# Relative attention: all projections ahead of the distance products, and two sets of four PSUM banks for the products

## The chip, the cores and the metric

One core of a Trainium2 chip runs one program that computes two transformer layers. The metric is the device time of one execution in microseconds (us). The engines are TensorE (PE; its weight loads are PEld), VectorE (DVE), ScalarE (ACT), GpSimd (POOL) and SyncE (SP), which here only issues DMAs.

## The reference

The change lies in one of six blocks, a self-attention with a bias by relative distance. 32 sequences of 64 rows go in, 128 features, 16 heads of 8 features:

```python
q = split_heads(lin(x, Wq, bq))
k = split_heads(lin(x, Wk, bk))
v = split_heads(lin(x, Wv, bv))
idx = r[None, :] - r[:, None] + (MAX_LEN - 1)
rel = rel_emb[idx]
qk = jnp.einsum('bhld,bhrd->bhlr', q, k) / np.sqrt(HEAD_DIM)
qk = qk + jnp.einsum('bhld,lrd->bhlr', q, rel)
att = jax.nn.softmax(qk, axis=-1)
out = jnp.einsum('bhlr,bhrd->bhld', att, v)
return lin(out.transpose(0, 2, 1, 3).reshape(B, L, D_MODEL), Wo, bo)
```

`x` is the layer-normalised input; the block's output is added to it.

## The kernel before

The 2048 rows are 16 tiles of 128 rows (two sequences each), in four groups of four tiles. `stage_relative` writes one instruction list per engine by hand; each engine runs its list in order, and semaphores hold it where it waits. Nothing is reordered by a scheduler.

**Projections, by group.** DVE normalises four tiles into `xn` (`rows_norm`, L2411). PE transposes them (`turn_rows`, L2218), ACT copies them to `XnT` (`rows_out`, L2345), PE multiplies by the weights of Q (L2225), K (L2226) and V (`group`, L2235). ACT takes Q and K out with their biases (L2351, L2353), DVE takes V out into `Vbd` (`values`, L2400).

**Distance products, by tile.** `distances(t)` (L2248) multiplies the tile's queries by 96 distances for each head. The result fills four PSUM banks (`psZ`), one for each of four groups of heads: 16 matmuls, which the trace records as 32. ACT copies banks 0 and 2 to SBUF (`zcopy`, L2335), DVE banks 1 and 3 (L2393), into one of eight slots of `Z`. A slot is written again eight tiles later, once its store has landed (semaphores `st0` to `st7`).

**The way through HBM.** SP stores a tile of `Z` (768 KB, L2149) to a scratch tensor, and loads it again with a step that shifts each row by its own number (four DMAs of 128 KB, L2159), into one of four buffers of `S2`. Each load waits for the store of its tile. SP's order is: store 0, store 1, store 2, load 0, store 3, load 1, store 4, load 2, store 5, load 3, stores 6 to 15, loads 4 to 15. A load from tile 4 on also waits until the scores of four tiles earlier have taken their bias (`biased`, `added`).

**Scores, by tile.** `score(t)` adds the loaded bias into PSUM (L2258) and the products of Q and K (L2265). DVE adds the other half of the bias (L2435), takes the maximum (L2437) and subtracts it (L2440), ACT exponentiates (L2374), PE transposes (`turn`, L2278) and multiplies by V (`mix`, L2288), then comes the output projection (L2298, L2304). POOL makes the masked keys `RK` (L2188).

PE's order before is: the transposes of group 0; then for each group its projections, the transposes of the next group, the distance products of its four tiles; then the scores. `distances(t)` writes bank i again once bank i of tile t-1 has been copied (`zo0` to `zo3`).

PSUM has eight banks of 128 x 512 f32, which the kernel names `psS[0]` and `psS[1]` (two banks each, "scores" in the profile), `psT` (two, "probsT"), `psO` and `psM` (one each, both "mixed").

Of the kernel before, what the change touches and what calls it, by code (L numbers as in the profile page):

```python
# [12 lines left out]
ACT = mybir.ActivationFunctionType  # L13
# [11 lines left out]
P = 128  # L25
TILES = B * S // P
# [292 lines left out]
class Attention:  # L319
# [69 lines left out]
    bias = None  # L389
# [1725 lines left out]
def stage_relative(K):  # L2115

    nc, w, row = K.nc, K.w, K.row
    SPAN, SLOTS5, AHEAD = 96, 8, 4
# [4 lines left out]
    with ExitStack() as st:  # L2123
# [4 lines left out]
        GT, GROUPS = 4, TILES // 4  # L2128
# [9 lines left out]
        m, mv, rstd = K.n5  # L2138
        xn = sb("xn", [P, 2, GT, D])
        psV = [K.psT[:, 0:512], K.psT[:, 512:1024]]  # L2140
        psZ = [K.psS[i // 2][:, (i % 2) * 512:(i % 2) * 512 + 4 * SPAN] for i in range(4)]

        with nc.Block() as block:
            @block.sync
# [61 lines left out]
            def _(pe):  # L2206
# [5 lines left out]

                def turn_rows(g):

                    pe.wait_ge(m["normed"], g + 1)
                    wait(pe, s["kout"], g)
                    for i in range(GT):
                        last = pe.transpose(K.psM[:, i * P:(i + 1) * P], xn[:, g % 2, i, :], K.ident)  # L2218
                    last.then_inc(m["turned"], 1)

                def group(g):
                    cols = slice(g * GT * P, (g + 1) * GT * P)
                    pe.wait_ge(m["copied"], g + 1)
                    wait(pe, s["qout"], g)
                    pe.matmul(K.psO[:, :], w("WqT"), K.XnT[:, cols], start=True, stop=True).then_inc(s["q"], 1)  # L2225
                    pe.matmul(K.psM[:, :], w("WkT"), K.XnT[:, cols], start=True, stop=True).then_inc(s["k"], 1)  # L2226
                    wait(pe, s["vout"], g - 1)
                    if g == 1:
                        pe.wait_ge(s["biasout"], 1)
                    wv = w("WvT").rearrange("p (c h d) -> p c h d", c=PAIRS, h=2)  # L2230
                    for i in range(GT):
                        for b in range(TB):
                            for hh in range(2):
                                lo = (g * GT + i) * P + 64 * b
                                last = pe.matmul(psV[g % 2][64 * hh:64 * hh + 64, i * P + 64 * b:i * P + 64 * b + 64],  # L2235
                                                 K.XnT[:, lo:lo + 64], wv[:, :, hh, :], start=True, stop=True)
                                if (i, b) == (GT - 1, TB - 1):
                                    last.then_inc(s["v"], 1)

                def distances(t):  # L2240

                    pe.wait_ge(s["qout"], t // GT + 1)
                    for i in range(4):
                        rows = slice(32 * i, 32 * i + 32)
                        wait(pe, s[f"zo{i}"], t)
                        for c in range(4):
                            lo = 32 - 32 * (c % 2)
                            last = pe.matmul(psZ[i][32 * c:32 * c + 32, :], QT[rows, t * P + 32 * c:t * P + 32 * c + 32],  # L2248
                                             relz[rows, lo:lo + SPAN, :].rearrange("p j h -> p (j h)"), start=True, stop=True)
                        last.then_inc(s[f"zr{i}"], 1)  # L2250

# [53 lines left out]

                biases()
                turn_rows(0)
                for g in range(GROUPS):
                    group(g)
                    if g == 0:  # L2310
                        pe.wait_ge(s["rel"], 1)
                    if g + 1 < GROUPS:
                        turn_rows(g + 1)
                    for t in range(g * GT, (g + 1) * GT):
                        distances(t)
                for i in range(4):
                    pe.wait_ge(s[f"zo{i}"], TILES)
                score(0)
                pe.wait_ge(s["const"], 3)
                pe.wait_ge(s["qout"], GROUPS)  # L2320
                pe.wait_ge(s["kout"], GROUPS)
                pe.wait_ge(s["vout"], GROUPS)
                for t in range(TILES + 2):
                    score(t + 1)
                    mix(t - 1)
# [4 lines left out]
            @block.scalar  # L2330
            def _(act):
                def zcopy(t, i):
                    act.wait_ge(s[f"zr{i}"], t + 1)
                    wait(act, s[f"st{t % SLOTS5}"], 16 * (t // SLOTS5))
                    act.copy(Z[:, t % SLOTS5, i, :, :], psZ[i].rearrange("p (j h) -> p j h", h=4)).then_inc(  # L2335
                        s[f"zo{i}"], 1)

                act.wait_ge(s["biasT"], 1)
                act.copy(bvb[:, :], psV[1][:, 0:P]).then_inc(s["biasc"], 1)

                def rows_out(g):
                    if g >= GROUPS:
                        return
                    act.wait_ge(m["turned"], g + 1)
                    act.copy(K.XnT[:, g * GT * P:(g + 1) * GT * P], K.psM[:, :]).then_inc(m["copied"], 1)  # L2345

                rows_out(0)
                for g in range(GROUPS):
                    cols = slice(g * GT * P, (g + 1) * GT * P)
                    act.wait_ge(s["q"], g + 1)  # L2350
                    act.activation(QT[:, cols], K.psO[:, :], ACT.Identity, bias=w("bq1")).then_inc(s["qout"], 1)  # L2351
                    act.wait_ge(s["k"], g + 1)
                    act.activation(KT[:, cols], K.psM[:, :], ACT.Identity, bias=w("bk1")).then_inc(s["kout"], 1)  # L2353
                    rows_out(g + 1)
                    for t in range(g * GT, (g + 1) * GT):
                        zcopy(t, 0)
                        zcopy(t, 2)

                def tcopy(t):
                    if not 0 <= t < TILES:  # L2360
                        return
                    for half in range(2):
                        act.wait_ge(s["turned"], 2 * t + half + 1)
                        wait(act, s["mixed"], t - 1)
                        act.copy(PT[:, t % 2, half * 512:(half + 1) * 512], K.psT[:, half * 512:(half + 1) * 512]).then_inc(
                            s["tcopied"], 1)

                def exp(t):
                    if t >= TILES:
# [12 lines left out]

                for t in range(TILES + 2):
                    tcopy(t - 1)
                    exp(t)
                    outT(t - 2)

            @block.vector
            def _(dve):
                def zcopy(t, i):  # L2390
                    dve.wait_ge(s[f"zr{i}"], t + 1)
                    wait(dve, s[f"st{t % SLOTS5}"], 16 * (t // SLOTS5))
                    dve.tensor_copy(Z[:, t % SLOTS5, i, :, :], psZ[i].rearrange("p (j h) -> p j h", h=4)).then_inc(  # L2393
                        s[f"zo{i}"], 1)

                def values(g):
# [17 lines left out]

                rows_norm(0)
                K.next_stats(dve, GROUPS - 1, None)
                dve.wait_ge(s["biasT"], 2)
                dve.tensor_tensor(boe[:, :], psV[1][:, P:2 * P], row("bo1"), ALU.add).then_inc(s["biasout"], 1)
                for g in range(GROUPS):
                    rows_norm(g + 1)  # L2420
                    values(g)
                    for t in range(g * GT, (g + 1) * GT):
                        zcopy(t, 1)
                        zcopy(t, 3)

                def shift(t):
                    if t >= TILES:
# [762 lines left out]
```

## Time and profile before

| | us |
|---|---|
| median of 3 runs | 1049.34 (1047.14 to 1051.15) |
| the profiled execution | 1048.41 |
| its span | 1046.6 |
| PE busy in the span | 951.4 (91%) |
| DVE, ACT, POOL busy | 645.6, 518.7, 458.5 |
| this stage, from its first matmul to the first of the next | 704.24 to 826.38 |

Times in the rows are us from the span's start, durations of one instruction in ns. A granted clock of 1.00 is TensorE at 2.4 GHz, 0.50 at 1.2 GHz. A row of the timeline merges neighbours of one kind (x32 is 32 records); in brackets stands how long the engine had been idle ahead of it, and what released it. The share of DMA is the mean busy share of 16 DMA engines.

### The profile page before, as it was taken

The numbers are of one execution on the slowest core, as the hardware profiler recorded it, in microseconds if no ns is written. First come the engines' busy times: TensorE is split into PE (matmuls) and PEld (weight loads), VectorE is DVE, ScalarE is ACT, GpSimd is POOL, SyncE is SP. The second block draws the span as 40 slices with busy tenths as digits, with TensorE's granted clock in tenths as the row PEclk, the third lists the DMA queues.
The fourth block names the chain that finished last, engine by engine and source line by source line (L and its number), as shares of the span: only waits on it lengthen the run. The fifth ranks groups of instructions, "written<-read, shape, count | busy, mean of one in ns | idle before, by whom it ended". The sixth has DMA issues, their size and how long they took to land. (4 is left out here: it accounts for less than half of the span.)

```text
span 1046.6 us, 26820 instructions
## 1 busy us (share of the span) xinstructions
PE 951.4 (91%) x10835; PEld 723.0 (69%) x10835; DVE 645.6 (62%) x1312; ACT 518.7 (50%) x1071; POOL 458.5 (44%) x505
## 2 busy tenths in 40 slices
PE   6999999999778878999999999989899788799993
PEld 5788888888556667888887666664365456668772
DVE  4555665556536648667788788855699576712334
ACT  3655555555335336666666566645455447242221
POOL 2322332433222536667768343413244375365343
PEclk9999999999899879999999999989999799699997
DMA  9300070000000010000000000006942100112326
GB/s 297 133 1 1 2 203 2 2 1 2 1 1 1 1 41 2 3 2 2 3 2 3 1 2 3 2 3 215 388 124 82 34 11 3 41 45 73 94 95 184
DMA packets 46490, 55.05 MB, mean 53 GB/s; under 512 B 4416, under 2 KB 38720, under 8 KB 45856
## 3 DMA queue, kind: packets, MB, share of 16 engines
q1 hardware_dynamic: 44384, 49.07, 14.9%
q0 software_dynamic: 1984, 4.26, 1.2%
q8 instruction: 88, 1.44, 0.6%
q14 instruction: 34, 0.28, 0.1%
HBM read 30.13 MB, written 23.19 MB: 51 GB/s over the span
## 5 line engine op out<-in xcount | busy, mean ns | idle before, releaser
L595 POOL TENSOR_TENSOR c_P<-c_P,c_rl 128x1024 f32<-128x1024 f32 x32 | 60.7, 1896 | 130.5 <-DVE c_rl L816 130.5
L1831 ACT COPY e_PT<-probsT 128x512 f32<-128x512 f32 x128 | 68.9, 591 | 82.7 <-PE probsT L1664 82.6
L683 PEld LDWEIGHTS mixed<-c_xs,c_AQ 128*128 128x128 f32 x512 | 66.0, 197 | 34.3 <-issue 34.2
L813 DVE TENSOR_REDUCE c_rl<-c_P 128x8 f32<-128x1024 f32 x32 | 39.0, 1220 | 78.1 <-ACT c_P L364 78.1
L1840 ACT ACTIVATE e_P<-e_P 128x512 f32<-128x512 f32 x128 | 74.6, 640 | 0.9 <-DVE e_P L1945 0.5
L711 PE MATMUL mixed<-c_PT,c_cs 128*128 128x512 f32 x128 | 69.0, 621 | 4.9 <-ACT c_RT L777 3.1
L683 PE MATMUL mixed<-c_xs,c_AQ 128*128 128x128 f32 x512 | 71.2, 285 | 1.9 <-POOL c_xs L581 1.1
L777 ACT COPY c_RT<-mixed 128x512 f32<-128x512 f32 x64 | 37.5, 586 | 63.0 <-PE mixed L711 63.0
L1664 PE MATMUL probsT<-W,e_P 128*128 128x128 f32 x512 | 68.2, 277 | 0.0
L697 PE MATMUL scores<-ctxT,c_GT 128*128 128x128 f32 x512 | 63.6, 277 | 2.0 <-ACT XnT L479 1.2
L721 PEld LDWEIGHTS mixed<-c_VO,c_RT 128*128 128x128 f32 x512 | 60.1, 196 | 5.3 <-ACT c_RT L777 5.3
L721 PE MATMUL mixed<-c_VO,c_RT 128*128 128x128 f32 x512 | 61.8, 280 | 2.0 <-ACT c_RT L777 2.0
L1942 DVE TENSOR_REDUCE e_mx<-scores 128x16 f32<-128x1024 f32 x32 | 39.1, 1223 | 39.0 <-PE scores L1650 38.9
L697 PEld LDWEIGHTS scores<-ctxT,c_GT 128*128 128x128 f32 x512 | 59.6, 192 | 4.8 <-issue 4.7
L1664 PEld LDWEIGHTS probsT<-W,e_P 128*128 128x128 f32 x512 | 57.8, 142 | 0.6
L768 ACT COPY c_GT<-mixed 128x256 f32<-128x256 f32 x128 | 41.3, 376 | 28.5 <-PE mixed L683 28.5
L386 ACT COPY c_PT<-probsT 128x512 f32<-128x512 f32 x64 | 34.3, 593 | 38.7 <-PE probsT L376 38.7
L1755 PEld LDWEIGHTS mixed<-e_V,e_PT 128*64 128x64 f32 x1024 | 33.2, 140 | 26.4 <-ACT e_PT L1831 25.6
L353 DVE TENSOR_REDUCE c_mx<-scores 128x8 f32<-128x1024 f32 x32 | 38.5, 1203 | 18.8 <-PE scores L697 18.8
L1984 DVE TENSOR_REDUCE e_mx<-scores 128x8 f32<-128x1024 f32 x32 | 39.0, 1218 | 15.4 <-PE scores L1735 14.9
L3030 POOL DMA_INDIRECT hbm_results<-e_yo,e_ids x30 | 28.8, 960 | 44.1 <-DVE e_yo L3005 38.6
L2188 POOL TENSOR_TENSOR u_RK<-u_KT,W 128x1024 f32<-128x1024 f32 x16 | 30.4, 1902 | 39.0 <-PE scores L2265 36.2
(403 smaller groups left out, 2340.2 us busy)
## 6 DMA issues: line engine op xcount, KB each, us to landing
hbm_dist<-u_Z SPq DMA_DIRECT2D x16, 768.0 KB, 7.6
u_S<-hbm_dist SPq DMA_DIRECT2D x64, 128.0 KB, 2.7
hbm_results<-c_blank SPq DMA_DIRECT2D x1, 3072.0 KB, 15.3
e_w<-in_w SPq DMA_DIRECT2D x12, 256.0 KB, 2.7
e_dT<-hbm_results SPq DMA_DIRECT2D x12, 256.0 KB, 4.5
W<-in_wpack SPq DMA_DIRECT2D x1, 2489.0 KB, 13.9
hbm_slots<-c_blank SPq DMA_DIRECT2D x6, 350.0 KB, 6.6
e_xin<-hbm_slots SPq DMA_DIRECT2D x6, 350.0 KB, 3.7
```

The source lines that it names most:

```text
L595: pool.tensor_tensor(pr, pr, bc(rl[:, a.up, :].unsqueeze(2), [P, PAIRS, KEYS]), ALU.mult).then_inc(s["scaled"], 1)
L683: last = pe.matmul(bank[:, (h % 4) * P:(h % 4 + 1) * P], AQ[:, h, :], xs[:, a.par, :], start=True, stop=True)
L697: last = pe.matmul(K.psS[a.up][:, c * KEYS:(c + 1) * KEYS], GT[:, a.par, a.u, 2 * c:2 * c + 2, :].rearrange("p h q -> p (h q)"), K.ctxT[:, ...
L711: pe.matmul(K.psO[:, :], cs[:, a.up, :], at.PT[:, a.up, r * 512:(r + 1) * 512], start=True, stop=True).then_inc(s["read"], 1)
L721: last = pe.matmul(K.psO[:, 0:D], RT[:, a.par, h, :], VO[:, h, :], start=(h == 0), stop=(h == HEADS - 1))
L768: last = act.copy(GT[:, a.par, b, 4 * r:4 * r + 4, :], bank[:, :].rearrange("p (h b q) -> p h b q", h=4, b=TB)[:, :, b, :])
L813: dve.tensor_reduce(rl[:, a.up, :], at.P[:, a.up, :].rearrange("p (g k) -> p g k", g=PAIRS), AX.X, ALU.add).then_inc(s["chain"], 1)
L1664: last = pe.transpose(K.psT[:, i * P:(i + 1) * P], Pr[:, n % 2, i * P:(i + 1) * P], K.ident)
L1831: act.copy(PT[:, n % 2, half * 512:(half + 1) * 512], K.psT[:, half * 512:(half + 1) * 512]).then_inc(s["tcopied"], 1)
L1840: act.activation(Pr[:, n % 2, cols], Pr[:, n % 2, cols], ACT.Exp, scale=0.5 if n < TOTAL else CSCALE).then_inc(s["exped"], 1)
L1942: dve.tensor_reduce(top, sc, AX.X, ALU.max).then_inc(s["maxed"], 1)
L1984: dve.tensor_reduce(top, sc, AX.X, ALU.max).then_inc(s["maxed"], 1)
```

## The change

The four groups are projected one after the other, with the transposes two groups ahead, in two sets of banks; the distance products of all 16 tiles follow. They alternate between two sets of four banks, which together are all of PSUM: even tiles in `psS`, odd tiles in `psT`, `psO`, `psM`. So `distances(t)` waits for the copies of tile t-2, no longer of t-1. The number of `Z` slots, SP's list and the scores stay. Diff, cut to its core (ACT's and DVE's loops are cut apart in the same way as PE's):

```diff
-        psZ = [K.psS[i // 2][:, (i % 2) * 512:(i % 2) * 512 + 4 * SPAN] for i in range(4)]
+        banks = bank_views(K)
+        psZ = lambda t, i: banks[4 * (t % 2) + i][:, 0:4 * SPAN]
+        psQ, psK, psR = [K.psO[:, :], banks[0]], [K.psM[:, :], banks[1]], [banks[2], banks[3]]
...
                 def turn_rows(g):
...
-                    wait(pe, s["kout"], g)
+                    wait(pe, m["copied"], g - 1)
...
                 def distances(t):
-                    pe.wait_ge(s["qout"], t // GT + 1)
                     for i in range(4):
...
-                        wait(pe, s[f"zo{i}"], t)
+                        wait(pe, s[f"zo{i}"], t - 1)
...
                 turn_rows(0)
+                turn_rows(1)
                 for g in range(GROUPS):
                     group(g)
-                    if g == 0:
-                        pe.wait_ge(s["rel"], 1)
-                    if g + 1 < GROUPS:
-                        turn_rows(g + 1)
-                    for t in range(g * GT, (g + 1) * GT):
-                        distances(t)
+                    turn_rows(g + 2)
+                pe.wait_ge(s["rel"], 1)
+                pe.wait_ge(s["qout"], GROUPS)
+                pe.wait_ge(s["kout"], GROUPS)
+                pe.wait_ge(m["copied"], GROUPS)
+                distances(0)
+                pe.wait_ge(s["vout"], GROUPS)
+                for t in range(1, TILES):
+                    distances(t)
+                for i in range(4):
+                    pe.wait_ge(s[f"zo{i}"], TILES - 1)
+                score(0)
+                pe.wait_ge(s["const"], 3)
                 for i in range(4):
                     pe.wait_ge(s[f"zo{i}"], TILES)
-                score(0)
...
                 for g in range(GROUPS):
-                    rows_norm(g + 1)
+                    rows_norm(g + 2)
                     values(g)
-                    for t in range(g * GT, (g + 1) * GT):
-                        zcopy(t, 1)
-                        zcopy(t, 3)
+                for t in range(TILES):
+                    zcopy(t, 1)
+                    zcopy(t, 3)
```

PE's list at the start of the stage, before (L2218 transposes, L2225 and L2226 project Q and K, L2235 V, L2248 distance products of four tiles):

```order
L2218 MATMUL mixed<-W,u_xn 128x128 x4
L2225 MATMUL mixed<-XnT,W 128x512
L2226 MATMUL mixed<-XnT,W 128x512
L2235 MATMUL probsT<-W,XnT 64x64 x16
L2218 MATMUL mixed<-W,u_xn 128x128 x4
L2248 MATMUL scores<-u_relz,u_QT 32x384 x64
```

The same place now, up to the products of the first two tiles (L2222, L2229, L2231, L2240 and L2252 are the same five steps):

```order
L2222 MATMUL scores<-W,u_xn 128x128 x8
L2229 MATMUL mixed<-XnT,W 128x512
L2231 MATMUL mixed<-XnT,W 128x512
L2240 MATMUL probsT<-W,XnT 64x64 x16
L2222 MATMUL scores<-W,u_xn 128x128 x4
...
L2229 MATMUL scores<-XnT,W 128x512
L2231 MATMUL scores<-XnT,W 128x512
L2240 MATMUL probsT<-W,XnT 64x64 x16
L2252 MATMUL scores<-u_relz,u_QT 32x384 x16
L2252 MATMUL probsT<-u_relz,u_QT 32x384 x8
L2252 MATMUL mixed<-u_relz,u_QT 32x384 x8
```

The first products stood behind the projections of one group and now stand behind those of four; eight transposes are ahead of the first projection where there were four.

DVE's list at the same place, before (L2411 normalises, L2418 makes the output bias, L2400 takes V out, L2393 copies distance products):

```order
L2418 TENSOR_TENSOR u_boe<-probsT,R 128x128
L2411 TENSOR_SCALAR u_xn<-X,n_mv,n_rstd 128x128 x4
L2400 TENSOR_TENSOR u_Vbd<-probsT,u_mask 128x128x8
L2393 COPY u_Z<-scores 128x384 x8
L2411 TENSOR_SCALAR u_xn<-X,n_mv,n_rstd 128x128 x4
L2400 TENSOR_TENSOR u_Vbd<-probsT,u_mask 128x128x8
L2393 COPY u_Z<-scores 128x384 x8
```

And now (L2419, L2427, L2408 and L2401):

```order
L2419 TENSOR_SCALAR u_xn<-X,n_mv,n_rstd 128x128 x4
L2427 TENSOR_TENSOR u_boe<-probsT,R 128x128
L2419 TENSOR_SCALAR u_xn<-X,n_mv,n_rstd 128x128 x4
L2408 TENSOR_TENSOR u_Vbd<-probsT,u_mask 128x128x8
L2419 TENSOR_SCALAR u_xn<-X,n_mv,n_rstd 128x128 x4
L2408 TENSOR_TENSOR u_Vbd<-probsT,u_mask 128x128x8 x3
L2401 COPY u_Z<-scores 128x384 x2
L2401 COPY u_Z<-probsT 128x384
L2401 COPY u_Z<-mixed 128x384
```

All four steps that take V out now stand ahead of the first copy of distance products, which alternates between the two sets of banks.

## Rows read from the trace of the kernel before

**Rows 1.** Busy time by stretch: us; busy us (instructions) per engine; clock; DMA share; GB/s.

```profile
704.00:712.80 8.80, 7.53 (x48) 4.09 (x49) 3.92 (x18) 2.22 (x4) 5.26 (x7) 0.59 0.00 0
712.80:747.90 35.10, 31.00 (x630) 13.60 (x629) 22.78 (x44) 19.86 (x41) 7.49 (x3) 1.00 0.92 336
747.90:757.90 10.00, 8.07 (x70) 3.19 (x70) 6.97 (x8) 3.41 (x6) 4.50 (x3) 1.00 1.03 383
757.90:812.00 54.10, 53.09 (x653) 33.46 (x650) 49.55 (x93) 30.82 (x62) 24.49 (x16) 1.00 0.37 103
```

**Rows 2.** Timeline of PE, groups 0 and 1 (start, us, engine, line, operation, [idle<-releaser]).

```profile
705.63 1.06 PE L2218 MATMUL mixed<-W,u_xn 128*128 128x128 f32 x4
707.36 2.07 PE L2225 MATMUL mixed<-XnT,W 128*128 128x512 f32 x2 [0.68 <-ACT XnT L2345]
...
712.79 0.93 PE L2248 MATMUL scores<-u_relz,u_QT 32*32 32x384 f32 x32
714.33 4.45 PE L2248 MATMUL scores<-u_relz,u_QT 32*32 32x384 f32 x96 [0.61 <-ACT u_Z L2335]
718.72 1.13 PE L2225 MATMUL mixed<-XnT,W 128*128 128x512 f32 x2
...
721.71 0.66 PE L2218 MATMUL mixed<-W,u_xn 128*128 128x128 f32 x4
722.30 0.93 PE L2248 MATMUL scores<-u_relz,u_QT 32*32 32x384 f32 x32
```

**Rows 3.** Timeline of DVE, the same stretch.

```profile
706.64 1.11 DVE L2411 TENSOR_SCALAR u_xn<-X,n_mv,n_rstd 128x128 f32<-128x128 f32 x4
712.36 1.22 DVE L2400 TENSOR_TENSOR u_Vbd<-probsT,u_mask 128x1024 f32<-128x1024 f32 x1 [4.60 <-PE probsT L2235]
713.80 1.02 DVE L2393 COPY u_Z<-scores 128x384 f32<-128x384 f32 x2 [0.22 <-PE scores L2248]
```

**Rows 4.** Timeline of SP's DMA issues: store 0; store 6; store 7; store 15; load 4's last.

```profile
714.92 0.37 SPq L2149 DMA_DIRECT2D hbm_dist<-u_Z  x1
...
734.13 0.34 SPq L2149 DMA_DIRECT2D hbm_dist<-u_Z  x1
...
734.63 0.34 SPq L2149 DMA_DIRECT2D hbm_dist<-u_Z  x1
...
747.69 0.32 SPq L2149 DMA_DIRECT2D hbm_dist<-u_Z  x1
...
753.66 0.50 SPq L2159 DMA_DIRECT2D u_S<-hbm_dist  x1
```

**Rows 5.** The same five DMAs in the view of DMA issues: KB, us to landing.

```profile
hbm_dist<-u_Z SPq DMA_DIRECT2D x1, 768.0 KB, 4.4
...
hbm_dist<-u_Z SPq DMA_DIRECT2D x1, 768.0 KB, 5.3
...
hbm_dist<-u_Z SPq DMA_DIRECT2D x1, 768.0 KB, 6.7
...
hbm_dist<-u_Z SPq DMA_DIRECT2D x1, 768.0 KB, 9.5
...
u_S<-hbm_dist SPq DMA_DIRECT2D x1, 128.0 KB, 5.4
```

**Rows 6.** Busy time by stretch: stores mixed with loads, then stores alone.

```profile
716.00:736.00 20.00, 18.24 (x368) 8.50 (x362) 13.16 (x28) 11.13 (x24) 4.58 (x1) 1.00 0.99 336
736.00:752.00 16.00, 14.40 (x221) 5.08 (x216) 9.07 (x15) 6.51 (x14) 1.84 (x1) 1.00 1.02 417
```

**Rows 7.** Timeline of PE, the scores of tiles 0, 1 and 4 and the first turn.

```profile
747.86 1.10 PE L2258 MATMUL scores<-u_S,W 128*128 128x512 f32 x2 [0.88 <-DVE u_Z L2393]
748.89 1.09 PE L2265 MATMUL scores<-u_RK,u_QT 64*64 64x512 f32 x8
...
753.98 1.18 PE L2278 MATMUL probsT<-W,u_P 128*128 128x128 f32 x8 [1.93 <-ACT u_P L2374]
...
763.33 1.02 PE L2258 MATMUL scores<-u_S,W 128*128 128x512 f32 x2
```

**Rows 8.** Busy time by stretch, where PE has little to do.

```profile
709.00:711.00 2.00, 2.00 (x3) 0.33 (x1) 0.00 (x0) 0.69 (x1) 0.18 (x1) 0.50 0.00 0
711.00:713.00 2.00, 2.00 (x53) 1.69 (x68) 0.65 (x1) 0.79 (x2) 1.05 (x1) 0.94 0.00 0
752.00:754.00 2.00, 0.07 (x5) 0.03 (x1) 1.93 (x4) 0.71 (x2) 1.83 (x2) 1.00 1.00 418
822.00:824.00 2.00, 0.88 (x4) 0.53 (x4) 0.58 (x2) 0.50 (x2) 0.00 (x0) 0.97 0.00 0
824.00:826.00 2.00, 0.71 (x2) 0.41 (x2) 1.25 (x5) 0.00 (x0) 0.00 (x0) 0.50 0.00 0
```

More of the change, by code:

```diff
@@ L2213, in turn_rows @@
                 def turn_rows(g):
+                    if g >= GROUPS:
+                        return
                     pe.wait_ge(m["normed"], g + 1)
-                    wait(pe, s["kout"], g)
+                    wait(pe, m["copied"], g - 1)
                     for i in range(GT):
-                        last = pe.transpose(K.psM[:, i * P:(i + 1) * P], xn[:, g % 2, i, :], K.ident)
+                        last = pe.transpose(psR[g % 2][:, i * P:(i + 1) * P], xn[:, g % 2, i, :], K.ident)
                     last.then_inc(m["turned"], 1)
@@ L2223, in group @@
                     pe.wait_ge(m["copied"], g + 1)
-                    wait(pe, s["qout"], g)
-                    pe.matmul(K.psO[:, :], w("WqT"), K.XnT[:, cols], start=True, stop=True).then_inc(s["q"], 1)
-                    pe.matmul(K.psM[:, :], w("WkT"), K.XnT[:, cols], start=True, stop=True).then_inc(s["k"], 1)
+                    wait(pe, s["qout"], g - 1)
+                    pe.matmul(psQ[g % 2], w("WqT"), K.XnT[:, cols], start=True, stop=True).then_inc(s["q"], 1)
+                    wait(pe, s["kout"], g - 1)
+                    pe.matmul(psK[g % 2], w("WkT"), K.XnT[:, cols], start=True, stop=True).then_inc(s["k"], 1)
                     wait(pe, s["vout"], g - 1)
@@ L2240, in distances @@
                 def distances(t):
-                    pe.wait_ge(s["qout"], t // GT + 1)
                     for i in range(4):
                         rows = slice(32 * i, 32 * i + 32)
-                        wait(pe, s[f"zo{i}"], t)
+                        wait(pe, s[f"zo{i}"], t - 1)
                         for c in range(4):
                             lo = 32 - 32 * (c % 2)
-                            last = pe.matmul(psZ[i][32 * c:32 * c + 32, :], QT[rows, t * P + 32 * c:t * P + 32 * c + 32],
+                            last = pe.matmul(psZ(t, i)[32 * c:32 * c + 32, :], QT[rows, t * P + 32 * c:t * P + 32 * c + 32],
                                              relz[rows, lo:lo + SPAN, :].rearrange("p j h -> p (j h)"), start=True, stop=True)
@@ L2307, in _ @@
                 turn_rows(0)
+                turn_rows(1)
                 for g in range(GROUPS):
                     group(g)
-                    if g == 0:
-                        pe.wait_ge(s["rel"], 1)
-                    if g + 1 < GROUPS:
-                        turn_rows(g + 1)
-                    for t in range(g * GT, (g + 1) * GT):
-                        distances(t)
+                    turn_rows(g + 2)
[11 more added lines that the diff above has]
+                pe.wait_ge(s["const"], 3)
                 for i in range(4):
                     pe.wait_ge(s[f"zo{i}"], TILES)
-                score(0)
[L2319 to L2322, printed above, removed]
                 for t in range(TILES + 2):
@@ L2334, in zcopy @@
                     wait(act, s[f"st{t % SLOTS5}"], 16 * (t // SLOTS5))
-                    act.copy(Z[:, t % SLOTS5, i, :, :], psZ[i].rearrange("p (j h) -> p j h", h=4)).then_inc(
+                    act.copy(Z[:, t % SLOTS5, i, :, :], psZ(t, i).rearrange("p (j h) -> p j h", h=4)).then_inc(
                         s[f"zo{i}"], 1)
@@ L2344, in rows_out @@
                     act.wait_ge(m["turned"], g + 1)
-                    act.copy(K.XnT[:, g * GT * P:(g + 1) * GT * P], K.psM[:, :]).then_inc(m["copied"], 1)
+                    act.copy(K.XnT[:, g * GT * P:(g + 1) * GT * P], psR[g % 2]).then_inc(m["copied"], 1)
                 rows_out(0)
+                rows_out(1)
                 for g in range(GROUPS):
@@ L2350, in _ @@
                     act.wait_ge(s["q"], g + 1)
-                    act.activation(QT[:, cols], K.psO[:, :], ACT.Identity, bias=w("bq1")).then_inc(s["qout"], 1)
+                    act.activation(QT[:, cols], psQ[g % 2], ACT.Identity, bias=w("bq1")).then_inc(s["qout"], 1)
                     act.wait_ge(s["k"], g + 1)
-                    act.activation(KT[:, cols], K.psM[:, :], ACT.Identity, bias=w("bk1")).then_inc(s["kout"], 1)
-                    rows_out(g + 1)
-                    for t in range(g * GT, (g + 1) * GT):
-                        zcopy(t, 0)
-                        zcopy(t, 2)
+                    act.activation(KT[:, cols], psK[g % 2], ACT.Identity, bias=w("bk1")).then_inc(s["kout"], 1)
+                    rows_out(g + 2)
+                for t in range(TILES):
+                    zcopy(t, 0)
+                    zcopy(t, 2)
                 def tcopy(t):
@@ L2392, in zcopy @@
                     wait(dve, s[f"st{t % SLOTS5}"], 16 * (t // SLOTS5))
-                    dve.tensor_copy(Z[:, t % SLOTS5, i, :, :], psZ[i].rearrange("p (j h) -> p j h", h=4)).then_inc(
+                    dve.tensor_copy(Z[:, t % SLOTS5, i, :, :], psZ(t, i).rearrange("p (j h) -> p j h", h=4)).then_inc(
                         s[f"zo{i}"], 1)
@@ L2416, in _ @@
                 K.next_stats(dve, GROUPS - 1, None)
+                rows_norm(1)
                 dve.wait_ge(s["biasT"], 2)
@@ L2419, in _ @@
                 for g in range(GROUPS):
-                    rows_norm(g + 1)
+                    rows_norm(g + 2)
                     values(g)
-                    for t in range(g * GT, (g + 1) * GT):
-                        zcopy(t, 1)
-                        zcopy(t, 3)
+                for t in range(TILES):
+                    zcopy(t, 1)
+                    zcopy(t, 3)
                 def shift(t):
```

## The prediction

> **What bounds the kernel now.** I read the stage by stretches first [rows 1]: which resource is full in each. From 757.9 us on PE is busy for 53.09 of 54.10 us, so whatever makes this last part start later makes the kernel longer by as much. In the distance stretch, 712.8 to 747.9, no engine is full: PE has 31.00 of 35.10 us. But the share of DMA is 0.92 there and 1.03 right behind it, up to 757.9. So I read the DMAs next.
>
> The timeline of PE shows why PE isn't full [rows 2]. The first tile's products take 0.93 us; the other three take 4.45 us or 1.48 each, and the same picture comes in each of four groups. Bank i of tile t can't be written before bank i of tile t-1 is out. DVE needs 1.02 us for its two copies of a tile [rows 3]. So PE works at one tile in about 1.53 us, with 0.5 us of waiting in each. This is what the second set of banks takes away.
>
> The DMAs tell another story [rows 4, 5]. Store 0 is issued at 714.92 and lands after 4.4 us. Store 6 lands at 734.13 + 5.3 = 739.4, store 7 at 741.3, store 15 at 757.2. These are 24.5, 26.4 and 42.3 us behind the issue of store 0. From store 7 to store 15 there are eight stores in 15.9 us, about 2.0 us each: slower than PE's 1.53 us per tile, so a backlog forms. In the view of stretches the DMA engines are full from 716 to 752 [rows 6], at 336 GB/s with loads among the stores and 417 GB/s with stores alone. The last part of load 4 is issued at 753.66 and lands at 759.1, 44.1 us after store 0; the scores of tile 4, which read it, start at 763.33 [rows 4, 5, 7]. That slack of 4.2 us is all that hides the DMA stretch today.
>
> **What the change does, part by part.** It makes the products faster and starts them later. What the DMA stretch cares about is the start alone.
>
> *The start.* PE now transposes group 1 ahead of the first projection. Its input ends at 707.75 on DVE [rows 3], some 0.2 us earlier in the new order, since the output bias stands behind it: 707.6. The four transposes take 1.06 us at the lower clock [rows 2], so group 0 starts at 708.7 instead of 707.36. From the first projection to the end of the next transposes were 712.79 - 707.36 = 5.4 us; partly at the lower clock, which rose in the window from 711 [rows 8]. The clock might rise at the same time or 1.3 us later, so group 0 ends between 713.4 and 714.1; I take 713.8. Group 1 with the next transposes takes 722.30 - 718.72 = 3.58 us, groups 2 and 3 without them 721.71 - 718.72 = 2.99 us each [rows 2]. The sum is 723.4 for the first distance product instead of 712.79. ACT (three copies) and DVE (1.22 + 1.11 us) need less per group than PE, and the double banks let them run beside it, so their moved steps cost nothing; without that cover each group would wait for a copy of some 0.7 us.
>
> *The first store.* Before, it went out 2.13 us after the first product. Now DVE must finish the V of group 3 first (1.22 us from 723.4), then copy for 1.02 us [rows 3]: 725.8 with the gaps. That is 10.9 us later than 714.92.
>
> *The products.* With two sets DVE's 1.02 us is the longest step, so a tile takes 1.03 us instead of 1.53; PE would be through 16 tiles at 741 instead of 747.5. But a slot of `Z` is used again eight tiles later, and the copy waits for the store. SP's list is the same, and each early load on it waits for a store to land, with the next store queued behind that load. So the stores land at the same distances from store 0 as before. Tile 8 would be copied at 8.2 us after store 0, when store 0 is down (4.4). Tile 14 waits for store 6 until 725.8 + 24.5 = 750.3, tile 15 for store 7 until 752.2. The copies of ACT and DVE wait there, behind them PE's products, and behind DVE's last copy the maximum of the scores. The wait for a bank, some 6 us in all, has become a wait for a slot.
>
> *The scores.* `score(0)` waits for the copy of tile 14, to 751.4 instead of 747.86. Its two steps take 2.1 us at the full clock [rows 7], or twice that if PE, with 0.93 us of work per 2 to 3 us, has fallen to the lower level. Scored would be tile 0 at 753.5 or 755.6, instead of 749.95. By this way the scores are 3.5 to 5.6 us late, and tile 4's turn comes at 766.9 to 769.0.
>
> *Load 4.* It stands behind store 15 in SP's list and in the DMA engines, which never run dry: at 751.4, when tile 14 is copied, some six stores are still under way. So it lands 44.1 us after store 0 as before, at 769.9, and tile 4 starts at 770.0. PE waits 1 to 3 us for it. Loads 5 and on follow at under 2 us each against 4.3 us per tile on PE, and don't hold anything. The two delays don't add up: the later one counts, 770.0 - 763.33 = 6.7 us. All that follows in the kernel is moved by it.
>
> *Moved at no cost.* POOL's addition of the output bias (`X`, L2197) comes some 15 us earlier, and nobody waits for it before the first output. POOL makes the keys of tiles 0 and 1 long ahead of the scores in both. SP moves past nothing.
>
> Against the profiled execution, 1048.41 us, the sum is 1055.1; the median of the runs is 0.9 us above that execution, so I forecast 1056.0 as a median.
>
> *A rule on the chip.* The timeline repeats one gap on PE in every tile [rows 2]. The Trainium skill, page "Perfetto Trace Analysis", section "Identifying Performance Opportunities", says under "Optimization Strategy" that such consistent bubbles can mean too little SBUF or PSUM for the next tile: by it more banks would bring what rival A gives. The same part says that where the most-contended engine changes over time, regimes are better interleaved: by it pulling PE's projections out from between the stores costs time, as my sum has it. The trace agrees with both readings of the gap, and the DMA share of 1.0 [rows 6] speaks for the second.
>
> **The rivals.**
>
> A: the slots don't bind, and the faster products count in full. Then copies end at 725.8 + 15 x 1.03 = 741.2 instead of 747.6, the scores come 6.4 us earlier, and the time is 1043. It decides at store 7, which would have to land 15.5 us after store 0 instead of 26.4: 8 stores and 4 loads, 8.4 MB, at some 560 GB/s instead of the 336 to 417 shown [rows 6]. For it speaks only that PE's gaps are real. Chance 0.07.
>
> B: the mixed stretch gets quicker, since stores come closer together at its start. If 36 us of DMA (716 to 752, 13.4 MB) all ran at 417 GB/s, it would be 32 us, so load 4 would land at most 3.9 us sooner: 6.7 - 3.9 = 2.8 us, or 1052.1. Against it: the DMA engines are at 0.99 there already [rows 6]. Chance 0.18.
>
> C: the clock adds to it. PE's level fell between 822 and 826 with 0.88 of 2 us busy, and didn't fall in 752 to 754, where PE had a single gap [rows 8]. If it falls during the products (0.93 us in 2 to 3 us) and is still or again low when load 4 is there, work for some 3 to 4 us takes twice its time: 2 us more, 1058. Chance 0.15.
>
> D: load 4 lands early enough, since its descriptors slip in between stores, and only the slots count: 3.5 to 5.6 us, 1053.5. Chance 0.10.
>
> **How the numbers follow.** My forecast, 1056.0, has the other 0.50. Its own range is 1054 to 1058 (the start is known to about 1.2 us). The range 1051.0 to 1060.0 takes in B, C and D and leaves out A and some of the tails. About 0.5%, 5.2 us, is what a measurement of this kernel can tell from no change, so slower means above 1054.6: most of my forecast (0.43) and C (0.15) and a little of D, 0.60. Within are the rest of it, B and D, 0.32. Faster is A and a tail, 0.08.
>
> **What would show it.** In the profile of the changed kernel the first product should start near 723.4 and the first store be issued near 725.8. A tile should take about 1.03 us up to tile 10, then the copies of ACT and DVE should wait for DMAs, tile 14 until about 750 and tile 15 until 752. PE should wait 1 to 3 us ahead of L2262 in the scores of tile 4, released by a load. DMA should be full from about 727 to 768. I'd be wrong if the copies never wait for a store (A), if store 7 lands in much less than 26 us after store 0 (B), if PE doesn't wait for a load at tile 4 (D), or if the first product comes before 721.

## The result, and the profile after

Twenty runs of each kernel, taken in turn: the median is 1052.7 us (1049.08 to 1058.08) after and 1048.09 us (1045.9 to 1053.51) before. The ratio is 1.004, with a 95% interval of 1.0023 to 1.0057: 4.2 us slower, 2.4 to 6.0. That is real, but inside the 0.5% that the prediction set as its bound for "no clear change". The profiled execution took 1054.9 us with a span of 1052.9, 6.3 us more than before's span. It isn't a typical one: seven of the twenty runs after lie between 1049.08 and 1050.13 us, thirteen, this one among them, between 1052.38 and 1058.08.

The stretches of the stage come first (busy time by stretch; the columns are those of [rows 1]): the projections, the distance products up to the first scores, the rest of the DMA stretch, and the scores.

```profile
704.00:723.30 19.30, 17.05 (x163) 10.23 (x163) 11.55 (x28) 8.11 (x13) 12.59 (x9) 0.81 0.01 1
723.30:751.30 28.00, 18.61 (x517) 8.86 (x513) 15.82 (x31) 12.93 (x30) 0.00 (x0) 0.83 0.91 318
751.30:765.00 13.70, 11.96 (x80) 4.90 (x80) 9.72 (x11) 5.30 (x10) 5.71 (x3) 0.84 1.01 420
765.00:819.00 54.00, 52.20 (x641) 32.53 (x644) 48.56 (x92) 29.89 (x61) 23.28 (x15) 1.00 0.45 120
```

Before, DMA was idle for the first 8.8 us of the stage; now it is idle for 19.3 us. Then it is full again, at 318 to 420 GB/s where [rows 6] had 336 to 417, and PE, with twice the banks, is busy for only 18.61 of 28 us in the distance stretch (before 31.00 of 35.10, with projections among them). The wait was not removed, it moved. Its new place is seen in the timeline of PE (columns as in [rows 2]):

```profile
705.61 1.06 PE L2222 MATMUL scores<-W,u_xn 128*128 128x128 f32 x4
707.59 1.12 PE L2222 MATMUL scores<-W,u_xn 128*128 128x128 f32 x4 [0.92 <-DVE u_xn L2419]
...
716.96 0.66 PE L2222 MATMUL scores<-W,u_xn 128*128 128x128 f32 x4 [0.75 <-DVE u_xn L2419]
...
723.34 0.95 PE L2252 MATMUL scores<-u_relz,u_QT 32*32 32x384 f32 x32
...
735.14 0.79 PE L2252 MATMUL mixed<-u_relz,u_QT 32*32 32x384 f32 x1 [1.88 <-issue]
...
742.82 1.41 PE L2252 MATMUL scores<-u_relz,u_QT 32*32 32x384 f32 x32 [2.05 <-ACT u_Z L2342]
...
747.28 0.96 PE L2252 MATMUL probsT<-u_relz,u_QT 32*32 32x384 f32 x8 [3.05 <-ACT u_Z L2342]
...
751.28 2.05 PE L2262 MATMUL scores<-u_S,W 128*128 128x512 f32 x2 [1.93 <-DVE u_Z L2401]
753.25 1.99 PE L2269 MATMUL scores<-u_RK,u_QT 64*64 64x512 f32 x8
755.17 1.32 PE L2262 MATMUL scores<-u_S,W 128*128 128x512 f32 x2
...
769.53 1.10 PE L2262 MATMUL scores<-u_S,W 128*128 128x512 f32 x2 [0.77 <-DMA u_S<-hbm_dist]
```

These rows answer to [rows 2, 7]. The stage starts where it did (705.61 against 705.63), the first product comes at 723.34 instead of 712.79, the first scores at 751.28 instead of 747.86, tile 4 at 769.53 instead of 763.33. The bias and score steps of tile 0 take 2.05 and 1.99 us instead of 1.10 and 1.09. PE's gaps name ACT and DVE; the timeline of DVE tells what those wait for.

```profile
724.62 1.01 DVE L2401 COPY u_Z<-scores 128x384 f32<-128x384 f32 x2
725.77 0.56 DVE L2401 COPY u_Z<-probsT 128x384 f32<-128x384 f32 x1
...
742.30 1.02 DVE L2401 COPY u_Z<-scores 128x384 f32<-128x384 f32 x2 [2.66 <-DMA hbm_dist<-u_Z]
746.76 0.56 DVE L2401 COPY u_Z<-probsT 128x384 f32<-128x384 f32 x1 [3.44 <-DMA hbm_dist<-u_Z]
...
750.00 1.02 DVE L2401 COPY u_Z<-scores 128x384 f32<-128x384 f32 x2 [2.21 <-DMA hbm_dist<-u_Z]
751.82 0.56 DVE L2401 COPY u_Z<-probsT 128x384 f32<-128x384 f32 x1 [0.80 <-DMA hbm_dist<-u_Z]
```

The last two rows are tiles 14 and 15: each waits until the store that holds its slot has landed. SP's issues and, in the view of DMA issues, their landings answer to [rows 4, 5]: store 0, store 6, store 7, store 15, load 4's last.

```profile
725.73 0.37 SPq L2151 DMA_DIRECT2D hbm_dist<-u_Z  x1
...
744.46 0.34 SPq L2151 DMA_DIRECT2D hbm_dist<-u_Z  x1
...
744.95 0.34 SPq L2151 DMA_DIRECT2D hbm_dist<-u_Z  x1
...
754.06 1.08 SPq L2151 DMA_DIRECT2D hbm_dist<-u_Z  x1
...
758.89 1.18 SPq L2161 DMA_DIRECT2D u_S<-hbm_dist  x1
```

They land after 3.7, 5.5, 6.8, 13.2 and 10.5 us. So stores 6, 7 and 15 and load 4 are down 24.2, 26.0, 41.5 and 43.7 us after the issue of store 0; before it was 24.5, 26.4, 42.3 and 44.1. The DMA stretch has kept its length within 0.8 us and starts 10.8 us later.

The profiles below begin the stage at 700.6 to 705.6 us, a difference that arises ahead of this stage. So they are compared by distances (us) from the stage's first transposes on PE:

| kernel | store 0 issued | scores of tile 0 | scores of tile 4 | next stage's first matmul |
|---|---|---|---|---|
| before | 9.29 | 42.23 | 57.70 | 120.75 |
| after | 20.12 | 45.67 | 63.92 | 126.75 |
| e5, after again | 20.75 | 45.81 | 64.97 | 133.11 |
| e9, after a third time | 20.10 | 45.81 | 64.08 | 126.97 |
| e1, one set of banks | 19.95 | 47.77 | 65.09 | 129.63 |
| e2, no waits for slots | 19.98 | 36.98 | 64.82 | 134.63 |
| e3, half stores, after's order | 19.91 | 40.46 | 57.78 | 120.89 |
| e4, half stores, before's order | 9.10 | 42.91 | 59.90 | 122.64 |
| e6, hybrid | 9.29 | 38.98 | 55.91 | 121.18 |
| e7, hybrid, load 4 early | 9.32 | 38.99 | 55.92 | 121.14 |
| e8, load 4 early | 20.12 | 45.52 | 62.85 | 128.18 |
| e10, load 4 early, again | 19.86 | 45.62 | 62.94 | 125.71 |
| e11, products twice | 19.90 | 54.24 | 71.59 | 134.80 |
| e12, products twice, load 4 early | 19.86 | 52.47 | 69.79 | 132.56 |

From tile 4 to the next stage's first matmul it is 62.83 us after and 63.05 before: what tile 4 loses, the stage loses. That isn't so in every profile: in e1, e6, e7 and e8 this last part takes 64.5 to 65.3 us, and in e5 and e2 more.

### The profile page after: what moved, and what is told of

Read it like the earlier page. It is cut to its first block and busy times, and to the rows that moved or that the text cites. A ratio compares the mean times of both kernels' runs of the same rounds, so it can differ in the third digit from the quotient of the medians.

```text
span 1052.9 us, 26806 instructions
## 1 busy us (share of the span) xinstructions
PE 950.1 (90%) x10835; PEld 724.1 (69%) x10835; DVE 647.5 (61%) x1312; ACT 518.5 (49%) x1071; POOL 458.4 (44%) x505
## 5 line engine op out<-in xcount | busy, mean ns | idle before, releaser
L1755 PEld LDWEIGHTS mixed<-e_V,e_PT 128*64 128x64 f32 x1024 | 33.2, 141 | 26.4 <-ACT e_PT L1831 25.6
L3039 POOL DMA_INDIRECT hbm_results<-e_yo,e_ids x30 | 28.8, 959 | 44.1 <-DVE e_yo L3014 38.6
```

## The experiments

**Do the second set of banks and the order each do something?** e1 keeps the new order and takes the second set away. Its diff against the changed kernel:

```diff
-        psZ = lambda t, i: banks[4 * (t % 2) + i][:, 0:4 * SPAN]
+        psZ = lambda t, i: banks[i][:, 0:4 * SPAN]
...
-                        wait(pe, s[f"zo{i}"], t - 1)
+                        wait(pe, s[f"zo{i}"], t)
...
-                    pe.wait_ge(s[f"zo{i}"], TILES - 1)
+                    pe.wait_ge(s[f"zo{i}"], TILES)
```

> The reordering alone: all projections first, but the distance products keep one set of four banks and wait for the copies of the tile before. Theory 1 (the late start of the stores is the price, the banks buy nothing): stores start within 0.5 us of where they start in the changed kernel, tile 14 is copied when store 6 is down, tile 4's scores wait for load 4; the time is that of the changed kernel within 2 us, about 1052 to 1056. Theory 2 (the second set of banks makes up for a part of the late start): 16 tiles at 1.53 us instead of 1.03 cost 8 us more, about 1060.

Measured: 1054.98 us, ratio to before 1.0065 (1.004 to 1.0089). The interval overlaps that of the changed kernel; in the profiles the second set is worth 2.1 us at tile 0 and 1.2 us at tile 4. The late start is the price, and the banks give back little of it. One part of the expectation missed: PE shows no wait for load 4 at tile 4 in e1, whose own scores are late enough by the slots and the clock (tile 0's bias step takes 2.04 us).

**Are the slots the only thing that holds the scores?** e2 lets the copies of tiles 8 to 15 go to spare places in SBUF, so they wait for no store; the stores of these tiles send old data. The core of the diff (ACT; DVE's is alike):

```diff
...
-                    wait(act, s[f"st{t % SLOTS5}"], 16 * (t // SLOTS5))
-                    act.copy(Z[:, t % SLOTS5, i, :, :], psZ(t, i).rearrange("p (j h) -> p j h", h=4)).then_inc(
...
+                    spare = PT[:, 0, (i // 2) * 512:(i // 2) * 512 + 4 * SPAN].rearrange("p (j h) -> p j h", h=4)
+                    act.copy(Z[:, t, i, :, :] if t < SLOTS5 else spare, psZ(t, i).rearrange("p (j h) -> p j h", h=4)).then_inc(
...
```

> The changed kernel without the wait for a Z slot: the products of tiles 8 to 15 are copied to spare places that nobody stores, while the stores of these tiles send the old slots, as many bytes in the same order (so the bias of eight tiles is left out of the computation). Theory 1 (the DMA stretch sets the end through load 4): the copies end near 742 and the scores of tile 0 start there, but PE then waits some 10 us for load 4 at tile 4, which starts within 1.5 us of 769.5; time within 1.5 us of the changed kernel's, 1051 to 1055. Theory 2 (the wait for slots is the price): scores 9 us earlier, time 1042 to 1045.

Measured: 1059.06 us, 1.0087 (1.0057 to 1.0118), slower than the changed kernel. PE's timeline at tiles 0 and 4, then the stretches from 752 us on:

```profile
738.46 1.10 PE L2262 MATMUL scores<-u_S,W 128*128 128x512 f32 x2 [0.28 <-DVE u_P L2408]
...
766.30 2.04 PE L2262 MATMUL scores<-u_S,W 128*128 128x512 f32 x2 [11.96 <-DMA u_S<-hbm_dist]
```

```profile
752.00:758.00 6.00, 2.34 (x43) 2.12 (x42) 3.70 (x6) 2.91 (x6) 1.91 (x1) 1.00 1.01 421
758.00:775.00 17.00, 8.70 (x54) 5.33 (x55) 3.89 (x6) 1.61 (x4) 1.90 (x1) 0.50 0.89 261
775.00:790.00 15.00, 15.00 (x185) 8.69 (x183) 12.01 (x22) 8.34 (x17) 5.72 (x3) 1.00 0.40 107
```

The scores of tile 0 come 8.7 us earlier, so the slots did hold them. Nothing is gained: PE stands for 11.96 us ahead of tile 4, which starts 44.84 us after store 0; load 4 landed 44.1 us after it before and 43.7 after. The expectation missed what happens behind the idle time: the clock is at 0.50 from 758 to 775 us, so tile 4 begins its work at that level, and the time is above the 1051 to 1055 of theory 1.

**Is it the bytes of the stores?** e3 sends half of each store in the changed kernel, e4 in the kernel before; the loads read within that half.

```diff
-                    sp.dma_start(dist[t, :, :], Z[:, t % SLOTS5, :, :, :].rearrange("p i j h -> p (i j h)")).then_inc(
+                    sp.dma_start(dist[t, :, 0:2 * SPAN * 4], Z[:, t % SLOTS5, 0:2, :, :].rearrange("p i j h -> p (i j h)")).then_inc(
...
-                                      bass.AP(dist.tensor, at, [[SPAN * HEADS - 4, 32], [SPAN * 4, 4], [1, S * 4]])).then_inc(
+                                      bass.AP(dist.tensor, at, [[SPAN * HEADS - 4, 32], [0, 4], [1, S * 4]])).then_inc(
```

> The changed kernel with stores of half the bytes (two of the four banks; the loads read the first bank four times, so their size stays and three quarters of the distance bias are left out of the computation). Theory 1: with the DMA stretch 15 us shorter neither a slot nor load 4 is late; copies end near 742, the scores start some 6 us earlier than in the kernel before, and the time is 1041 to 1044. Theory 2 (something else in the new order costs, such as the clock or instruction fetching): 1048 or more.

> The kernel before with the same halved stores, as the base of the run above (the same three quarters of the distance bias are left out). Theory 1: nothing there waits for a DMA, so the time stays within 1.5 us of the kernel before, 1047 to 1049. Theory 2 (the full DMA engines slow the copies or the matmuls in the kernel before, too): 2 us or more faster.

Measured: 1047.15 us, 0.9981 (0.9959 to 1.0003), and 1047.5 us, 0.9985 (0.9965 to 1.0005). With half the bytes the late order no longer costs anything against the early one that these intervals can show, so the bytes behind store 0 are what made it late. The 1041 to 1044 of theory 1 didn't come, nor the 1048 of theory 2. DVE's copies in e3 show one reason, and the stretch behind them another:

```profile
735.09 1.02 DVE L2401 COPY u_Z<-scores 128x384 f32<-128x384 f32 x2 [3.49 <-DMA hbm_dist<-u_Z]
...
737.98 0.56 DVE L2401 COPY u_Z<-probsT 128x384 f32<-128x384 f32 x1 [1.88 <-DMA hbm_dist<-u_Z]
...
740.53 1.02 DVE L2401 COPY u_Z<-scores 128x384 f32<-128x384 f32 x2 [1.53 <-DMA hbm_dist<-u_Z]
```

```profile
738.00:748.00 10.00, 8.25 (x48) 2.18 (x52) 5.04 (x9) 2.55 (x6) 1.90 (x1) 0.53 1.01 398
```

Slots still bind, though tile 14 is copied 5.2 us earlier than in the changed kernel (39.18 us after the first transposes instead of 44.39). The early loads are unchanged and still stand between the stores on SP, so store 6 is issued 15.79 us after store 0, only 2.9 us sooner than in the changed kernel. And the first scores run at the low clock. The time of this kernel also spread widely, 1042.76 to 1050.95, and the profile is of its fastest run. For e4 theory 1 held, but in its profile, too, tile 0's bias step takes 2.04 us, and the clock is 0.56 and 0.58 between 740 and 748 us, with no wait for a slot or a load. So the low clock at tile 0 also comes without these waits.

**Is load 4 a limit of its own?** e8 gives the changed kernel a fifth buffer and issues load 4 behind store 11 instead of behind store 15; e10 is the same kernel in a second sample. e5 and e9 are the changed kernel unaltered, as second and third sample of it.

```diff
-    SPAN, SLOTS5, AHEAD = 96, 8, 4
+    SPAN, SLOTS5, AHEAD = 96, 8, 5
...
+                    if t == 11:
+                        load(4)
```

> The changed kernel with a fifth load buffer, and load 4 issued behind store 11. It takes away PE's wait at tile 4 (0.77 us in the profile) and leaves the wait for slots. Theory 1 (two delays of nearly the same length, the later counts): 0.5 to 2 us faster than the changed kernel, still 3 us or more above the kernel before. Theory 2 (load 4 alone is the price): back to the time of the kernel before.

> The changed kernel with load 4 behind store 11 once more: its first profile was the slowest of its 13 runs. Expected time 1049 to 1051. Tile 4 should start 61 to 63 us behind the first transposes of the stage (63.9 and 65.0 in the changed kernel, 57.7 before), with no wait for a load and no low clock behind tile 4.

> The changed kernel once more, for a second profile and as a base on this chip. The first profile has a span 6.3 us longer than the kernel before; the 20 runs say 4.2 us (2.4 to 6.0). If the profile is typical: 1.006. If the clock differs from run to run and the first profile had a slow one: 1.004, and another place or length of the lower level in the records of the gated products.

> The changed kernel a third time. Its two profiles show PE waiting 0.8 and 1.96 us for load 4 at tile 4, and in the second TensorE's clock falls for 6.8 us right behind that wait. Moving load 4 up gave back 3 to 5 us, more than either wait. If wait and clock together are the cause, a third profile shows a wait of 0.5 to 3 us again, with or without a fall behind it, and a time of 1052 to 1055. If the wait is always under 1 us and no fall follows, the gain of the early load 4 is still open.

Measured: with load 4 early 1049.64 us, 1.0005 (0.9988 to 1.0023), then 1051.55 us, 1.0047 (1.0027 to 1.0066); the changed kernel 1054.63 us, 1.0056 (1.0039 to 1.0073), and 1053.05 us, 1.0044 (1.0026 to 1.0062). The two pairs disagree: against e5, on its chip, e8 is 5.0 us faster by the median, and theory 2 seems to hold; against e9, on another chip, e10 is 1.5 us faster by the median and not at all by the ratio. The two samples with load 4 early lie 0.4% apart, more than their intervals admit. So what load 4 alone costs in the timed runs, between nothing and 5 us, is open. The profiles agree better: tile 4 comes at 62.85 and 62.94 us with load 4 early, and at 63.92, 64.97 and 64.08 without. In the profile of e10 PE no longer waits for a load, and tile 0 is still scored at half the clock:

```profile
746.91 2.04 PE L2264 MATMUL scores<-u_S,W 128*128 128x512 f32 x2 [1.86 <-DVE u_Z L2403]
...
764.23 1.02 PE L2264 MATMUL scores<-u_S,W 128*128 128x512 f32 x2
```

Tile 4 comes 62.94 us after the stage's start instead of 63.92. So in this profile the slots and the clock alone make it 5.2 us late (62.94 - 57.70): 3.4 us of it at the scores of tile 0, the rest about what the two steps of tile 0 take longer at half the clock (in the changed kernel 4.04 instead of 2.19 us). Load 4 adds the last 1 us.

The second sample of the changed kernel (e5) also shows a cost that the first doesn't: PE waits 1.96 us for load 4, and right behind that the clock falls. In the third (e9) the wait is 0.79 us and no fall follows; by its own expectation that leaves the gain of the early load open. The stretches of e5 around tile 4:

```profile
762.00:769.00 7.00, 4.99 (x60) 3.19 (x58) 6.04 (x10) 4.70 (x9) 2.51 (x2) 1.00 1.07 304
769.80:776.60 6.80, 6.80 (x53) 4.78 (x53) 3.89 (x6) 1.56 (x4) 1.90 (x1) 0.52 0.76 182
```

There the next stage begins 68.14 us behind tile 4 instead of 62.83.

**Can the clock be kept up by more work?** e11 computes the products of tiles 10 to 15 twice, so that PE has work while the copies wait for slots; e12 has load 4 early as well.

```diff
-                        for c in range(4):
+                        for c in [0, 1, 2, 3] * (2 if t >= 10 else 1):
```

> The changed kernel with each distance product of tiles 10 to 15 computed twice into the same bank, so that PE has twice the work while the copies wait for stores. Theory 1 (in the gated stretch the low clock costs little, since load 4 sets the end): the clock stays at its upper level more often, the scores of tile 0 take 2.1 us instead of 4, the wait for load 4 grows to 2 to 4 us, and the time stays within 1.5 us of the changed kernel, 1052.5 to 1055.5. Theory 2 (the low clock in the gated stretch is most of the price): 3 us or more faster.

> Both: load 4 early, and the products of tiles 10 to 15 twice. With no wait for a load, the clock's level then shows in the time: if it stays up, the scores start 2 us sooner than with load 4 early alone, 1047 to 1049; if that changes nothing, what is left is the wait for slots, 1049 to 1051.

Measured: 1058.14 us, 1.0102 (1.0069 to 1.0135), and 1057.61 us, 1.0079 (1.0049 to 1.0109). Both theories missed. The stretches of e11:

```profile
730.00:740.00 10.00, 8.37 (x138) 3.97 (x138) 2.23 (x4) 1.44 (x3) 0.00 (x0) 0.54 1.05 347
740.00:750.00 10.00, 10.00 (x180) 5.09 (x172) 2.79 (x5) 2.87 (x6) 0.00 (x0) 0.50 1.03 400
```

Up to 731.63 PE had paused for 2.44 us; from there on it is busy all the time, and the granted clock is the lower one all the same. The doubled products at that level took longer than the stores, so PE itself became the bound: from 733 us on DVE's copies wait for PE and no longer for a DMA, and the scores of tile 0 came 8.6 us later than in the changed kernel. What the half clock costs the changed kernel can't be read from these two.

**Can the second set pay where the first store isn't delayed?** The hybrid (e6) keeps groups 0 and 1 in the old order with one set of banks, then projects groups 2 and 3 together and alternates between two sets for tiles 8 to 15. Its core against the kernel before; e7 adds the two edits of e8.

```diff
+        psZ = lambda t, i: banks[(4 * (t % 2) if t >= 8 else 0) + i][:, 0:4 * SPAN]
...
-                        wait(pe, s[f"zo{i}"], t)
+                        wait(pe, s[f"zo{i}"], t if t <= 8 else t - 1)
...
-                for g in range(GROUPS):
+                for g in range(2):
...
+                turn_rows(3)
+                group(2)
+                group(3)
+                for t in range(8, TILES):
+                    distances(t)
```

> A version in between: groups 0 and 1 are projected and multiplied in the old order, so the stores start as early as in the kernel before; groups 2 and 3 are projected together, and tiles 8 to 15 alternate between the two sets of banks. Theory 1: store 0 goes out near 715 and store 15 lands near 757 as in the kernel before, the copies end some 4 us earlier, load 4 is just in time at 759; time 4 us below the kernel before, 1043 to 1046. Theory 2 (two sets of banks don't pay whatever the stores do): 1047 to 1050.

> The version in between with a fifth load buffer, and load 4 issued behind store 11 instead of behind store 15. Theory 1: load 4 lands some 6 us before it is wanted; if it was just in time without that, the time is that of the version in between within 1 us. If load 4 held tile 4 there: 1 to 3 us faster than it.

Measured: 1043.6 us, 0.996 (0.9939 to 0.9981), and 1043.6 us, 0.9951 (0.9933 to 0.9969). The hybrid beats both kernels. PE's timeline at its scores, and the stretches:

```profile
743.77 1.10 PE L2272 MATMUL scores<-u_S,W 128*128 128x512 f32 x2
...
760.70 1.02 PE L2272 MATMUL scores<-u_S,W 128*128 128x512 f32 x2
```

```profile
714.00:743.70 29.70, 26.57 (x595) 13.46 (x572) 19.77 (x40) 17.92 (x38) 5.43 (x2) 1.00 0.98 356
...
751.60:755.00 3.40, 3.40 (x29) 1.08 (x28) 1.33 (x2) 1.24 (x3) 0.52 (x1) 0.54 1.02 374
```

Store 0 goes out at 9.29 us as before, the clock is full through the products, and the scores of tile 0 come 3.25 us earlier. At tile 4 1.8 us are left, since the clock is low for 3.4 us in between. Load 4 isn't the limit there: e7 with it early gives the same.

The time is that of theory 1, but no profile shows where the 4 us come from. The stage as a whole takes 121.18 us in e6 and 121.14 in e7, against 120.75 before: the 1.8 us are lost again at its end, where the clock falls earlier. The stretches there, of e6 and then of before:

```profile
810.00:820.00 10.00, 8.19 (x118) 6.82 (x114) 7.76 (x25) 5.08 (x10) 1.20 (x2) 0.81 0.01 2
820.00:826.00 6.00, 3.14 (x21) 1.98 (x19) 2.19 (x9) 0.53 (x2) 0.00 (x0) 0.50 0.00 0
...
810.00:820.00 10.00, 8.44 (x119) 6.45 (x115) 8.91 (x22) 5.80 (x13) 1.00 (x2) 1.00 0.01 2
820.00:826.00 6.00, 3.02 (x39) 2.09 (x38) 3.41 (x13) 1.04 (x4) 0.20 (x1) 0.82 0.00 0
```

Both profiled executions (1046.91 and 1048.49 us) were slower than the median of their kernel. So the gain rests on the timed runs; whether typical executions keep the 1.8 us isn't shown. Nor is it shown what the second set brings by itself, as the hybrid also moves the projections of group 3.

## Why the prediction was right, and where it was off

**The start and the first store.** First product forecast at 723.4, measured 723.34; first store 725.8, measured 725.73. One part inside was missed: two of DVE's normalisations took 1.79 and 2.87 us instead of the 1.11 of [rows 3], and PE waited 0.75 us for one of them at 716.96. That the sum came out is partly luck: group 0 ended at 713.24, 0.6 us ahead of the 713.8 taken and outside the 713.4 to 714.1 allowed for it, and this made up for the wait.

**The products.** A tile was taken at 1.03 us; DVE's copies came two tiles per 1.86 us, 0.93 us each: a copy takes 0.55 us and the next starts 0.47 us after it. This changed nothing, as the slots end the stretch: tile 14 was forecast to be free at 750.3 and tile 15 at 752.2, and they came at 750.00 and 751.82. Forecast also was that rival A fails for this reason. e2 shows the other half of it: even with free slots the time isn't 1043, as load 4 stands behind.

**The gap on PE.** PE's gap in every tile [rows 2] was real and was removed up to tile 8, and e1 shows that its removal is worth some 1 to 2 us in this order. The hybrid, which leaves the projections of groups 0 and 1 where they were, gained with the same banks. The Trainium skill, page "Perfetto Trace Analysis", section "Identifying Performance Opportunities", says under "Optimization Strategy" that consistent bubbles can mean too little SBUF or PSUM for the next tile, and that interleaving may help where the most-contended engine changes over time. The time of the hybrid agrees with the second, and e1 gives the first little weight here.

**The scores and the clock.** `score(0)` at 751.4 came at 751.28, at half the clock, the later of the two cases given. The clock of rival C did fall while the copies waited for slots, with PE busy for 6.29 of 10.50 us:

```profile
735.00:739.00 4.00, 3.86 (x95) 2.24 (x97) 1.96 (x4) 1.25 (x4) 0.00 (x0) 0.57 1.04 341
739.00:745.00 6.00, 3.18 (x84) 1.23 (x64) 1.67 (x4) 1.33 (x4) 0.00 (x0) 1.00 1.03 351
745.00:755.50 10.50, 6.29 (x43) 1.81 (x44) 3.26 (x7) 2.58 (x6) 0.08 (x1) 0.52 1.03 404
```

The first fall, to 0.57, stands right behind the pause of 1.88 us at 735.14 that nothing in the profile explains, the second behind waits for slots. In this execution the wait for load 4 hid what the low clock cost at tile 0, and there was no fall behind load 4; in e5 there was.

**Load 4.** Forecast 44.1 us after store 0, tile 4 at 770.0 with PE waiting 1 to 3 us. It landed after 43.7 us, tile 4 started at 769.53, and PE waited 0.77 us. Rival D, that only the slots count, is wrong by about 1 us in the profiles; in the timed runs e8 and e10 don't agree on it. That the two delays don't add up but the later one counts is shown by the profiles of e2 and e10 from both sides: either delay alone leaves tile 4 5 us late or more.

**The size.** The term that was mis-sized is the 6.7 us at tile 4, taken as the change of a typical run. The traces give it: 6.2 us, in e5 7.3, in e9 6.4. The sum against the profiled execution, 1055.1, came at 1054.9. The timed runs give less: 4.2 us (2.4 to 6.0) in the comparison above, and by the ratios 5.9 and 4.6 us in e5 and e9. So the time lay in the range and 3.3 us below the forecast of 1056.0, and "slower by over 0.5%", which had 0.60, was on the wrong side of its bound; "within 0.5%" with 0.32 held. About 1.3 us of the 3.3 is the base: the forecast added to a median of 1049.34, and twenty runs give 1048.09. Most of the rest is that the profiled execution after was itself 2.2 us above the median of its kernel, so its 6.2 us at tile 4 may be more than a typical run loses. What those runs do otherwise is open: no run of the changed kernel under 1053 us was profiled. Only one execution of the kernel before has been profiled, and runs of one kernel spread over some 8 us.

## What to carry to other kernels

Before freeing a producer from its own waits, look at what the full resource behind it counts from: here 42 us of DMA ran from the first store (42.3 before, 41.5 after), so moving that store back by 10.8 us cost more than the banks could return. Use the extra buffers only where they don't delay the first item of the full resource, as in the hybrid (0.4% faster than before in the timed runs). Where two limits end close together, removing one shows the other, and idle time ahead of the second can cost the clock as well, as in e2.

## What the runs showed of the hardware that was not expected

A fully busy PE doesn't have to run at the full clock: in e11 it was busy for 10.00 of 10 us with 32 x 32 tiles of f32 and was granted 0.50, after a pause of 2.44 us; before, the same products ran at 1.00 [rows 1]. After a wait of 11.96 us in e2 and of 1.96 us in e5 the work that followed ran at 0.50 to 0.52 for several us. A wait of 0.77 us in the changed kernel was followed by 1.00, and so was one of 1.93 us in the kernel before [rows 7, 8]. So the length of the last wait alone doesn't tell whether the clock falls.

An issue on SP takes longer when stores are issued directly behind one another: in the changed kernel stores 6 and 7 took 0.34 us each, store 8 0.93, stores 9 to 15 1.08 to 1.10 and load 4's last 1.18, against 0.32 for store 15 and 0.50 for load 4's last in [rows 4]. The share of DMA was about 1.0 in both, so full DMA engines alone aren't the reason. Before, too, stores 6 to 11 went out one behind the other, and their issues grew from 0.34 to 1.17 us; its later stores came one by one. Store 15 and load 4's last landed after 13.2 and 10.5 us instead of 9.5 and 5.4, and yet the whole stretch kept its length.

Up to 735.14 PE stood for 1.88 us with nothing in the profile to release it, while DMA was full. Such a pause, of 0.55 to 2.58 us, stands ahead of a product into `psO` or `psM` ("mixed") in every profile with two sets of banks, eleven in all, and in none of the three with one set (before, e1, e4). The cause is open.
